# A transformer block in one kernel: rebuilt prologue, moved moments, group loop written out, padding tables placed later

### What does this kernel compute?

```python
x = x + tanh(g_xattn[0]) * attention(layernorm(x), ctx, ctx)      # 16 heads of 16
#   q, k, v = projections with bias; scores = (q k^T + skew(q Er^T)) / 4, causal, softmax, times v
x = x + tanh(g_ffn[0]) * ffn(layernorm(x))
#   scores = softmax(xt @ gate_w.T); idx = top_k(scores + gate_b, 2)   # 8 experts
#   y_e = swiglu((xt @ w1_e.T + b1_e) * (xt @ w3_e.T + b3_e)) @ w2_e.T + b2_e
#   out = sum over the two chosen experts of score * y_e, plus one shared expert of the same form
#   swiglu(h): g = min(h[::2], 7), l = clip(h[1::2], -7, 7); g * sigmoid(1.702 g) * (l + 1)
```

### What does the change do?

- Prologue. Nine blocks are turned around in seven PSUM banks instead of one, each with its own semaphores. Er is loaded once and repeated by GpSimd, where eight DMAs were; the q and k biases come in four DMAs of rows and are turned around on TensorE, where sixteen DMAs of single columns were. ScalarE copies Wq out, VectorE copies Wk out. The fills of V and PT move from VectorE to GpSimd. The first two placings of q, eight copies each on ScalarE, are shared out among VectorE, ScalarE and GpSimd. The projection of q for stage 1 comes ahead of v.
- Attention loop. The normalizing of the next batch's tiles and the moments of finished tiles, which stood at the ends of units, go between the scores of the heads.
- FFN. The loop of VectorE that normalizes groups of four tiles and copies them is written out. Three of the weight pieces of the seventh expert are turned around before the wait for the chosen experts; ScalarE's exponential comes one piece earlier. The tables of padding slots and of each tile's expert are made behind the first and third shared steps of VectorE, and GpSimd no longer waits for them before it scatters the first rows.

```diff
@@ -266,20 +280,17 @@
             xv = t.x_dram.rearrange("b (t p) d -> p (b t) d", p=P)
             sp.dma_start(X[:, 0:TB, :], xv[:, 0:TB, :]).then_inc(x_first, 16)
             for n, w in enumerate((t.Wq, t.Wk, t.Wv)):
-                sp.dma_start(w_in[:, n], w.rearrange("(k p) d -> p k d", p=P)).then_inc(w_loaded, 16)
+                if n == 1:
+                    sp.dma_start(er_rows[:, :, 0, :], t.Er.rearrange("(t p) d -> p t d", p=P)).then_inc(er_loaded, 16)
+                    sp.dma_start(low_rows[:], t.c_low_rows).then_inc(c_load, 16)
+                    for w2, src in enumerate((t.bq, t.bk)):
+                        for g in range(2):
+                            sp.dma_start(b_rows[:, w2, :, g, :], src.rearrange("(c h d) -> c h d", c=STAGES, h=HS)).then_inc(b_loaded, 16)
+                sp.dma_start(w_in[:, n], w.rearrange("(k p) d -> p k d", p=P)).then_inc(w_loaded[n], 16)
             sp.dma_start(ctx_first, t.ctx_dram[0].rearrange("(t p) d -> p t d", p=P)).then_inc(ctx_loaded, 16)
-            for r in range(P // DH):
-                sp.dma_start(er_in[:, :, r, :], t.Er.rearrange("(t p) d -> p t d", p=P)).then_inc(er_loaded, 16)
-            sp.dma_start(low_rows[:], t.c_low_rows).then_inc(c_load, 16)
             sp.dma_start(tanh_g[:, 0:1], t.g_xattn.rearrange("(a n) -> a n", a=1).broadcast_to([P, 1])).then_inc(c_load, 16)
             sp.dma_start(tanh_g[:, 1:2], t.g_ffn.rearrange("(a n) -> a n", a=1).broadcast_to([P, 1])).then_inc(c_load, 16)
-            for n, (dst, src) in enumerate(((bq, t.bq), (bk, t.bk))):
-                v = src.rearrange("(c h d) -> h d c", c=STAGES, h=HS)
-                for h in range(HS):
-                    for g in range(2):
-                        r = ROWS * h + DH * g
-                        sp.dma_start(dst[r:r + DH, :], v[h], allow_slow_non_contiguous=True).then_inc(b_loaded, 16)
-            sp.dma_start(bv[:], t.bv.rearrange("(a n) -> a n", a=1).broadcast_to([P, D])).then_inc(b_loaded, 16)
+            sp.dma_start(bv[:], t.bv.rearrange("(a n) -> a n", a=1).broadcast_to([P, D])).then_inc(bv_loaded, 16)
             sp.dma_start(X[:, TB:TILES, :], xv[:, TB:TILES, :]).then_inc(x_rest, 16)
 
 
@@ -301,7 +312,7 @@
                 store(0, u)
                 if u < LEAD - 1:
                     load(0, u)
-            sp.wait_ge(misc, PRE_NUMBER["er"])
+            sp.wait_ge(turned_mm, len(TURNED))
             sp.dma_start(t.consts[:], t.c_table).then_inc(t.const_in, 16)
             sp.dma_start(t.gate_in[:], t.gate_w).then_inc(t.gate_in_done, 16)
...
@@ -357,11 +368,26 @@
                 nc.gpsimd.affine_select(out=d, in_=d, compare_op=ALU.is_ge, fill=MASKED, base=0,
                                         pattern=[[0, HS], [-1, P]], channel_multiplier=1).then_inc(masked, 1)
 
-            for q in sum(qz, []):
+            for q in qz[0] + qz[1]:
                 nc.gpsimd.memset(q[:].bitcast(F32), 0.0).then_inc(q_zero, 1)
-            pool.wait_ge(q_zero, STAGES * HS)
+            pool.wait_ge(er_loaded, 16)
+            nc.gpsimd.tensor_copy(er_in, er_rows.broadcast_to([P, TB, P // DH, DH])).then_inc(er_spread, 1)
+            for q in qz[2] + qz[3]:
+                nc.gpsimd.memset(q[:].bitcast(F32), 0.0).then_inc(q_zero, 1)
+            for v in V:
+                nc.gpsimd.memset(v[:], 1.0).then_inc(ones_in, 1)
+            pool.wait_ge(ones_in, 2)
+            nc.gpsimd.memset(V[1][:, :, :, 0:DH], 0.0).then_inc(t_out, 1)
+            for pt in PT:
+                nc.gpsimd.memset(pt[:], 1.0).then_inc(t_out, 1)
             split_k(0, 0, PRE_NUMBER["k"])
             pool.wait_ge(k_split, 2)
+            pool.wait_ge(q_low, 2)
+            for h in range(HS):
+                r = slice(ROWS * h, ROWS * (h + 1))
+                o = slice((ROWS * h + P // 2) % P, (ROWS * h + P // 2) % P + ROWS)
+                nc.gpsimd.tensor_copy(qz[1][h][o, :], qs[r, :].bitcast(F32)).then_inc(q_other, 1)
+            pool.wait_ge(q_other, 2 * HS)
             mask(0, 1)
             mask(1, 1)
...
@@ -429,22 +450,33 @@
 
             act.wait_ge(ln_var, 1)
             nc.scalar.activation(rstd[:, 0:TB], var[:, 0:TB], ACT.Sqrt).then_inc(ln_root, 1)
-            evict("xnT0", 0, PRE_NUMBER["xnT0"])
-            evict("xnT1", 0, PRE_NUMBER["xnT1"])
+            act.wait_ge(turned_mm, TURNED.index("wq") + 1)
+            src = TURNED_BANK["wq"][:].rearrange("p (k n a d) -> p k n a d", k=KD, a=1, d=DH)
+            for k in range(KD):
+                nc.scalar.activation(wqT[:, k].rearrange("p c h g d -> p (c h) g d"),
+                                     src[:, k].broadcast_to([P, STAGES * HS, 2, DH]), ACT.Copy).then_inc(wq_out, 1)
+            act.wait_ge(turned_mm, TURNED.index("b") + 1)
+            nc.scalar.activation(b_qk[:], pM[:, 0:2 * STAGES], ACT.Copy).then_inc(b_out, 1)
+            for k in range(KD):
+                act.wait_ge(turned_mm, TURNED.index(f"xnT{k}") + 1)
+                nc.scalar.activation(xnT[:, k, :], TURNED_BANK[f"xnT{k}"][:], ACT.Copy).then_inc(xn_out, 1)
+            act.wait_ge(b_out, 1)
+            evict("q", 0, PRE_NUMBER["q0"])
+            act.wait_ge(q_zero, STAGES * HS)
+            act.wait_ge(q_low, 1)
+            for h in range(HS - 1):
+                place_other(h)
+            evict("xk", 0, PRE_NUMBER["k"], pO)
+            first_e(range(2))
+            evict("q", 1, PRE_NUMBER["q1"])
+            first_e(range(2, TB))
             act.wait_ge(c_load, 48)
             nc.scalar.activation(tanh_g[:], tanh_g[:], ACT.Tanh).then_inc(g_done, 1)
-            act.wait_ge(b_loaded, 16 * B_DMAS)
-            evict("q", 0, PRE_NUMBER["q0"])
-            act.wait_ge(q_zero, STAGES * HS)
-            place_both(0)
-            evict("xk", 0, PRE_NUMBER["k"])
-            first_e(range(TB))
-            evict("q", 1, PRE_NUMBER["q1"])
+            act.wait_ge(q_low, 2)
+            evict("q", 2, PRE_NUMBER["q2"], pO)
+            first_e(range(TB, LEAD))
             act.wait_ge(ln_var, 3)
             nc.scalar.activation(rstd[:, TB:], var[:, TB:], ACT.Sqrt).then_inc(ln_root, 1)
-            place_both(1)
-            evict("q", 2, PRE_NUMBER["q2"])
-            first_e(range(TB, LEAD))
             for h in range(HS - 1):
                 exponent(0, h, 0)
...
@@ -584,29 +614,41 @@
             inverse_roots(first, 0)
             for i in first:
                 normalize(i, i)
-            for n, wT in enumerate((wqT, wkT)):
-                dve.wait_ge(misc, n + 1)
-                src = pM[:].rearrange("p (k n d) -> p k n d", k=KD, d=DH)
-                for k in range(KD):
-                    for g in range(2):
-                        last = nc.vector.tensor_copy(wT[:, k, :, :, g, :].rearrange("p c h d -> p (c h) d"), src[:, k])
-                last.then_inc(misc_out, 1)
-            dve.wait_ge(misc, PRE_NUMBER["wv"])
-            nc.vector.tensor_copy(wvT[:], pM[:].rearrange("p (k n) -> p k n", k=KD)).then_inc(misc_out, 1)
-            evict("ctxT0", 0, PRE_NUMBER["ctxT0"])
-            evict("ctxT1", 0, PRE_NUMBER["ctxT1"])
-            dve.wait_ge(misc, PRE_NUMBER["er"])
-            nc.vector.tensor_copy(er[:], pM[:]).then_inc(er_split, 1)
+            dve.wait_ge(turned_mm, TURNED.index("er") + 1)
+            nc.vector.tensor_copy(er[:], TURNED_BANK["er"][:]).then_inc(er_split, 1)
             dve.wait_ge(er_split, 1)
-            nc.vector.tensor_tensor(er[LOWER, :], pM[LOWER, :], er[LOWER, :].bitcast(F32), ALU.subtract).then_inc(misc_out, 1)
+            nc.vector.tensor_tensor(er[LOWER, :], TURNED_BANK["er"][LOWER, :], er[LOWER, :].bitcast(F32), ALU.subtract).then_inc(er_out, 1)
+            src = TURNED_BANK["wk"][:].rearrange("p (k n a d) -> p k n a d", k=KD, a=1, d=DH)
+            for k in range(KD):
+                nc.vector.tensor_copy(wkT[:, k].rearrange("p c h g d -> p (c h) g d"),
+                                      src[:, k].broadcast_to([P, STAGES * HS, 2, DH])).then_inc(wk_out, 1)
+            for k in range(KD):
+                dve.wait_ge(turned_mm, TURNED.index(f"ctxT{k}") + 1)
+                nc.vector.tensor_copy(ctxT[:, k, :], TURNED_BANK[f"ctxT{k}"][:]).then_inc(ctx_out, 1)
             dve.wait_ge(c_load, 48)
             split_q(0, PRE_NUMBER["q0"])
+            dve.wait_ge(q_zero, HS)
+            dve.wait_ge(q_low, 1)
+            for h in range(HS):
+                r = slice(ROWS * h, ROWS * (h + 1))
+                nc.vector.tensor_copy(qz[0][h][r, :], qs[r, :].bitcast(F32)).then_inc(q_split, 1)
+            o = slice((ROWS * (HS - 1) + P // 2) % P, (ROWS * (HS - 1) + P // 2) % P + ROWS)
+            nc.vector.tensor_copy(qz[0][HS - 1][o, :], qs[r, :].bitcast(F32)).then_inc(q_other, 1)
+            dve.wait_ge(turned_mm, TURNED.index("wv") + 1)
+            nc.vector.tensor_copy(wvT[:], TURNED_BANK["wv"][:].rearrange("p (k n) -> p k n", k=KD)).then_inc(wv_out, 1)
+            split_q(1, PRE_NUMBER["q1"])
+            dve.wait_ge(q_zero, 2 * HS)
```

(188 more changed lines are left out.)

45 lines of the change are left out of this document (18 added, 27 removed).

### Where does the old version spend its time?

The page is one execution under the profiler, slowest core; times in us unless marked ns, Lnnn a source line. Parts: engine busy times, 40 slices in busy tenths (PEclk is TensorE's granted clock), DMA queues, the critical chain, the costliest instruction groups (busy, mean ns, idle before and its releaser), DMA issues. The chain is left out here.

```text
span 1303.1 us, 31386 instructions
## 1 busy us (share of the span) xinstructions
PE 1180.6 (91%) x8206; PEld 837.7 (64%) x8207; DVE 1036.3 (80%) x2817; ACT 695.6 (53%) x1449; POOL 595.1 (46%) x774
## 2 busy tenths in 40 slices
PE   3599999999989999999999788999999999999994
PEld 2377777787877877777777574555545555555552
DVE  4478888888888888888888658999977777777774
ACT  1767677676777767677776573333123333333331
POOL 2145555555554555555455200777323344333333
PEclk9789999999999999999999898999999999999997
DMA  6577686767767777777768672544833333333332
GB/s 171 160 256 257 244 289 234 281 250 265 261 241 272 260 268 250 267 242 263 271 234 296 205 233 74 145 132 135 188 72 56 55 54 56 56 56 53 56 55 26
DMA packets 105188, 235.88 MB, mean 181 GB/s; under 512 B 24536, under 2 KB 65248, under 8 KB 96704
## 3 DMA queue, kind: packets, MB, share of 16 engines
q1 hardware_dynamic: 89984, 211.23, 49.3%
q0 software_dynamic: 15168, 24.23, 9.7%
HBM read 124.43 MB, written 110.99 MB: 181 GB/s over the span
## 5 line engine op out<-in xcount | busy, mean ns | idle before, releaser
L411 ACT ACTIVATE S<-S,low 128x128 f32<-128x128 f32 (+3 forms) x515 | 289.5, 562 | 186.4 <-DVE low L534 179.8
L541 DVE COPY PT<-pT 128x512 f32<-128x512 f32 (+1 forms) x352 | 224.3, 637 | 70.4 <-PE pT L712 65.9
L1513 PE MATMUL ph<-W,xT 128*128 x568 | 268.5, 595 | 0.0
L534 DVE CUSTOM_DVE_ANT_0 S<-pK,R 128x128 f32<-128x128 f32 (+3 forms) x516 | 241.7, 478 | 4.6 <-issue 2.7
L704 PE MATMUL pK<-kz,qz 128*128 128x128 f32 (+3 forms) x516 | 198.9, 391 | 23.5 <-DVE low L534 23.0
L1062 POOL DMA_INDIRECT out_dram<-y_both,add_idx x71 | 118.0, 1662 | 204.0 <-DMA out_dram<-y_both,add_idx 185.6
L712 PE MATMUL pT<-ident,S 128*128 128x128 f32 x1280 | 203.8, 279 | 8.0 <-ACT S L411 4.8
L405 ACT ACTIVATE E<-pE 128x512 f32<-128x512 f32 (+1 forms) x364 | 199.1, 548 | 6.1 <-PE pE L698 4.4
L1231 DVE TENSOR_TENSOR u<-ph,B 128x512 f32<-128x512 f32 x206 | 139.9, 687 | 60.6 <-PE ph L1513 47.5
L712 PEld LDWEIGHTS pT<-ident,S 128*128 128x128 f32 x1280 | 146.6, 141 | 36.8 <-issue 20.6
L357 POOL TENSOR_SCALAR_AFFINE_SELECT R<-R 128x512 f32<-128x512 f32 x130 | 82.4, 634 | 168.2 <-DMA R<-rel 154.3
(11 more groups left out here) (173 smaller groups left out, 1855.1 us busy)
## 6 DMA issues: line engine op xcount, KB each, us to landing
rel<-E SPq DMA_DIRECT2D x33, 1024.0 KB, 4.8
R<-rel SPq DMA_DIRECT2D x33, 1024.0 KB, 5.6
rel<-E SPq DMA_DIRECT2D x33, 768.0 KB, 4.0
R<-rel SPq DMA_DIRECT2D x33, 768.0 KB, 6.6
rel<-E SPq DMA_DIRECT2D x33, 512.0 KB, 2.9
R<-rel SPq DMA_DIRECT2D x33, 512.0 KB, 4.9
scratch<-in_L_ffn_w_dram SPq DMA_DIRECT2D x40, 256.0 KB, 3.4
xrow<-slot_rows SPq DMA_DIRECT2D x71, 128.0 KB, 2.1
```

The lines of the kernel that those rows point to most:

```text
L411: nc.scalar.activation(s, s, ACT.Exp, bias=low[i][:, h:h + 1], scale=-1.0).then_inc(expd, 1)
L534: nc.vector.tensor_tensor_reduce(out=S[i][:, h, :], in0=pK[h % 2][:, 0:WIDTH[i]], in1=R[i][:, h, :], scale=-SCALE, scalar=-MASKED, op0=ALU ...
L541: nc.vector.tensor_copy(PT[n % 2][:, h:h + len(hs), 0:i + 1, :], place(n, h)[:, 0:len(hs) * (i + 1), :].rearrange("p (h j) q -> p h j q", ...
L1513: return nc.tensor.matmul(ph[k][:], rows, W13[:, e, c, at:at + F2], start=(c == 0), stop=(c == KD - 1))
```

### What were the times without the change?

| | us |
|---|---|
| time, median of 3 | 1304.37 (1303.28 to 1306.02) |
| profiled execution, its time | 1304.81 |
| profiled execution, its span | 1303.1 |
| busy: PE, DVE | 1180.6 (91%), 1036.3 (80%) |
| busy: ACT, POOL | 695.6 (53%), 595.1 (46%) |

### Faster or slower?

Change in run time: -1.7%.

The kernel after took 1281.54 us (median of 4, 1275.09 to 1282.20) against 1303.82 us (1300.75 to 1306.02) for the kernel before: the ratio is 0.9833, with a 95% interval of 0.9811 to 0.9856, and the medians differ by 22.3 us. The profiled execution has a span of 1280.2 us against 1303.1.

What follows compares the result with a forecast made beforehand. Taken as bounds: a serial prologue chain on one bank, then ScalarE; TensorE and VectorE together in the loop; a chain of adds in the last 71 steps. Gains 17 + 2 + 3 + 3 = 25 us, about 1279 us, range 1270 to 1289.

Steps and rivals of the forecast that it cites:

- A bank for each block, and no small loads ahead: Prologue: separate banks and loads not behind 24 small DMAs bring the first q projection from 28.70 to about 15 us.
- The queue: Prologue: loads no longer queue behind 24 small DMAs, part of bringing the first q projection to about 15 us.
- The chain of stores and reads stays: Into the loop: the 21.3 us chain remains, fifth store near 46 us, loop's steady state about 17 us earlier.
- Placings shared among the engines: Prologue: sharing ScalarE's placings brings the first relative scores from 40.13 to about 23 us, 17 us earlier.
- the second hold of ScalarE: Prologue: ScalarE's second eight placings held the fifth unit's relative scores until 61.39 us; removal gives perhaps a little over 17 us.
- The loop carries this to its end: Attention loop: the prologue's gain of about 17 us is carried through to the loop's end.
- Normalizing and moments inside the loop: Attention loop: normalizing and moments only change places, 2 us of gain.
- the forecast's way to the other side: Attention loop: additions between scores delay every head's score, 1 us in each of 32 stages, 32 us, about 1311 us.
- The group loop written out, 3 us: Start of the FFN: 3.00 us of issue at the loop that is written out goes.
- Weight pieces, exponential and tables, 3 us: FFN before shared steps: three of ten weight pieces and the tables leave the path, about 3 us together.
- the tables cost nothing later: Shared steps: moved tables cost nothing, as TensorE is busy 20.00 of 20 us against VectorE's 18.67.

### Why was the prediction right, and which of its steps were wrong?

The main cause of the measured gain is the prologue. With the new prologue alone the kernel took 1286.35 us against 1303.09, ratio 0.9873 (0.9836 to 0.9909), 16.7 of the whole 22.3 us. The forecast gave it 17 us and the whole change 25, and 1279 us against 1281.54 measured. That the total held is in part luck, as terms missed in both directions: by the traces the loop gave 4.7 us where 2 were forecast, the start of the FFN with its shared steps 2.0 where 6 were, and of the prologue's 16.0 us 14.0 were left one stage into the loop.

**A bank for each block, and no small loads ahead: right as a pair, wrong in the reasons.** The forecast put the first q projection at 15 us (16.59 measured, 28.70 before) and the first relative scores at 23 (24.43). It gave the evictions of the single bank as the reason that the projection began late. With the blocks turned one at a time again and all else new, the projection began at 22.20, 5.6 us of 12.1, and the kernel took 1284.35 us, ratio 0.9872. With Er's eight and the biases' sixteen DMAs put back it began at 18.83, 2.2 us of 12.1, and the kernel took 1286.00 us, ratio 0.9871. The change has 0.9833 (0.9811 to 0.9856), and both intervals (0.9843 to 0.9900 and 0.9852 to 0.9891) overlap it, so which of the two is worth more is not shown.

The queue, which the forecast blamed, is not what those 2.2 us came from. With the loads put back GpSimd has no copy of Er to wait for and starts its fills earlier, beside VectorE's layer norm: two of VectorE's instructions on 128x4 elements took 3.22 and 1.46 us there, against 0.73 and 0.55, and its normalizing began at 12.69 instead of 9.55 us. The queue shows later. The load of the other tiles of x, issued at 20.73 instead of 9.30 us, was in flight when the first scores were stored, and the read behind the first store was issued at 36.73 instead of 27.78 us. The forecast had no term for this collision, but it cost little: the stage between the first two copies of a stage's attention products took 21.43 us against 20.18 in four other kernels with the new prologue, so at most 1.3 us (in the change it took 23.74, with the gaps on entering the loop inside it). In the kernel before there was no such collision: the load had landed near 35.8 us, ahead of the first store at 41.88.

The rest of the 12.1 us was not tried alone. The trace before shows two more waits that the new prologue lacks: TensorE began the first block only when the third weight had landed (8.30 us against 6.25), and Wq's block was copied out behind VectorE's layer norm (12.68 us against 8.04, where ScalarE does it). Wv's block, 1.9 us, also stood ahead of the q projection.

**The chain of stores and reads stays: right in its length, wrong as what the loop waits for.** From the first to the fifth store it is 21.33 us, 25.73 to 47.06, against 41.88 to 63.20 before. But with the small loads put back the fifth store came at 57.12, 10.1 us later, and the first score only 2.3 us later, at 49.64. In the change the first score comes behind VectorE's moments of the other tiles, which end near 46.6 us. Before, it came behind ScalarE's eviction of the third q, which stood behind ScalarE's second eight placings (VectorE's next instruction is the first score, at 63.35):

```profile
62.69 0.75 DVE L527 SCALAR_TENSOR_TENSOR qs<-qhi,low_rows,xq 128x512 fp32r<-128x512 f32 x1 [7.15 <-ACT xq L398]
```

**Placings shared among the engines: wrong.** The forecast took ScalarE's eight placings as a hold on the first relative scores, and its second eight as a small further gain. With all sixteen back on ScalarE the kernel took 1277.89 us, no slower than the change. The first relative scores then began 10.0 us behind the start of the q projection (7.2 to 7.8 with the placings shared), but the first score 30.1 us behind it (29.9 to 30.8), since it waits for VectorE's moments and not for them. So the second hold of ScalarE, real before, was not removed by the sharing. In this run, as in the change, the second q projection stands ahead of v and began at 27.78 us, against 50.21 before; that this order is what removed the hold is likely, and it was not tried alone.

**"The loop carries this to its end": nearly.** The 16.0 us at the first score were 14.0 at the second copy of pO, VectorE's copy of a stage's attention products (76.44 us against 90.47). On entering the loop's code engines stand idle with nothing to wait for, which the profile calls issue. Waits of the kernel after between 47 and 77 us, and then one of the kernel before between 63 and 91 us (engine, line, what it waited for, us in total, times, longest):

```profile
ACT S L435 <- issue: 5.3, 1, 5.3
...
PEld pT L755 <- issue: 3.4, 3, 3.0
```

```profile
PEld pT L712 <- issue: 2.1, 3, 1.7
```

ScalarE had no such gap before, and TensorE a shorter one. From the first score to the second copy of pO the kernel before took 27.12 us and the change 29.09. With the same prologue it was 31.36 us with the old loop and FFN (gaps of 5.8 us on TensorE and 5.5 on ScalarE) and 31.24 with the tables made earlier in the FFN, and with the placings back on ScalarE 27.78. So 2 us more or less here cannot be laid to any one step of the change. Why the gaps differ was not settled.

**Normalizing and moments inside the loop: gain right, size wrong.** 2 us were forecast. The 30 stages between the second and the 32nd copy took 617.17 us against 621.89, and with the old loop behind the new prologue 622.60. So the forecast's way to the other side, a delay of every head's score worth up to 32 us, did not come true. The gain is all in the stage with the moments. Copies of pO around that stage of the third batch, before and then after:

```profile
277.58 0.69 DVE L547 COPY oT<-pO 128x512 f32<-128x512 f32 x1 [0.65 <-PE pO L731]
...
297.87 0.68 DVE L547 COPY oT<-pO 128x512 f32<-128x512 f32 x1
...
319.14 0.69 DVE L547 COPY oT<-pO 128x512 f32<-128x512 f32 x1 [0.48 <-PE pO L731]
```

```profile
262.42 0.69 DVE L584 COPY oT<-pO 128x512 f32<-128x512 f32 x1 [0.66 <-PE pO L774]
...
282.18 0.69 DVE L584 COPY oT<-pO 128x512 f32<-128x512 f32 x1 [0.66 <-PE pO L774]
...
303.46 0.69 DVE L584 COPY oT<-pO 128x512 f32<-128x512 f32 x1 [0.48 <-PE pO L774]
```

The stage with the moments goes from 20.29 to 19.76 us in this batch, and by 0.5 to 0.9 us in each of the eight, 4.8 in all; the next takes 21.27 and 21.28. The stage behind that is the one with the normalizing: 19.76 and 19.75 us. Moving that did nothing.

**The group loop written out, 3 us: wrong in size.** VectorE's 2.75 us without a reason at the loop's start are gone, but the stretch from the moments to the logits went only from 32.39 to 31.36 us: TensorE, busy 29.07 of those 31.36 us, takes the rest. Over all runs this stretch was 31.1 to 32.0 us with the loop written out and 32.4 and 33.5 without. A gap of 3.00 us in the chain of waits is not 3.00 us of time when the engine behind it has a backlog to catch up with.

**Weight pieces, exponential and tables, 3 us, and "the tables cost nothing later": the last wrong.** The stretch from the logits to the first shared addition shrank by 5.6 us, of which the tables are about 4.0 (before, VectorE made them from 795.74 to its first addition at 799.71). Of the other 1.6, the earlier exponential is 0.7 (VectorE's wait for it fell from 2.65 to 1.95 us), and the pieces turned ahead of the wait for the chosen experts are 0.9: VectorE's idle time before the counts' copy fell from 1.15 to 0.21 us, as the four matmuls that count ran at full clock. But the shared steps grew by 4.6 us, so that 1.0 of the 5.6 is left where 3 were forecast. The forecast read VectorE's 18.67 busy us of 20 as room. Starts of the minimum in successive shared steps of the kernel after:

```profile
780.01 0.29 DVE L1415 TENSOR_SCALAR g_lin<-u 128x256 f32<-128x256 f32 x1
...
786.45 0.29 DVE L1415 TENSOR_SCALAR g_lin<-u 128x256 f32<-128x256 f32 x1
...
791.00 0.30 DVE L1415 TENSOR_SCALAR g_lin<-u 128x256 f32<-128x256 f32 x1
...
796.89 0.29 DVE L1415 TENSOR_SCALAR g_lin<-u 128x256 f32<-128x256 f32 x1
```

A step is 4.5 us, and the two that carry a table are 6.44 and 5.89: 3.3 of the 4.0 us given back. With the tables made ahead of the first shared step again the kernel took 1280.14 us, the same as with the change. Another 2.7 us went in one step of 7.26 us, in which VectorE waited for GpSimd's scatter. That is not the tables' doing: with the old FFN behind the new prologue one step took 6.36 us, with the tables ahead of the first shared step none did, and with the blocks of the prologue turned one at a time none did either, though the tables were late there.

### What carries over to other kernels?

When a part of a change is put back to price a reason, look in its trace for the wait that moved: putting small loads back moved the first projection by 2.2 us, but through GpSimd's fills beside VectorE's layer norm and not through the queue. The end of a startup has its own last wait: here it was VectorE's moments, and a chain of stores that ended 10 us later moved the first score by only 2.3. Work moved behind the first step of a pipelined phase is free only if the engine that takes it has slack within one step; a busy share of 18.67 in 20 us on an engine in the step's cycle of dependences was no slack. Before sharing copies out among engines, ask whether what waits for them is on the path. And compare two traces of the same code before explaining a microsecond.

### What did the runs show of the hardware?

- VectorE's four normalizing instructions of 128x256 took 1.38 us in all (407 to 411 ns each) when GpSimd was quiet, and 2.62 to 3.52 us in six runs beside GpSimd's fills (685 to 1112 ns each in the change), so that an earlier start by 2.83 us came to nothing. One TENSOR_SCALAR on 128x4 elements took 0.17 us before and 3.22 us when GpSimd's fills followed each other beside it, longer than any one of the fills; the TENSOR_TENSOR instructions between took 0.16 us in both. The Trainium skill, "SBUF — State Buffer", section "SBUF: two separate sides", says that a GpSimd instruction and a VectorE instruction in a two-port performance mode, or with two SBUF inputs against a GpSimd instruction that reads SBUF, lock one shared pair of ports for the whole of an instruction, and that the other fully blocks. The traces agree with that in which instructions grew longer; that these ran in such a mode no trace shows.
- The same chain of four stores and four reads took 20.6 to 21.5 us in seven traces, and 29.4 us (27.71 to 57.12) with a 3584 KB load in flight at its start. The first store took 2.0 us to land in the change and 9.0 us beside the load.
- The granted clock of TensorE between the logits and the first shared step was 0.81 before (a mean of its levels of 1.2 and 2.4 GHz) and 1.00, all at 2.4 GHz, after. Before, TensorE waited 3.68 us for the chosen experts with no pieces left ahead of that wait, and the granted clock was 0.50, the level of 1.2 GHz, from 784 to 790 us; the four matmuls that count took 2.07 us at it, and 1.13 us at 1.00 in the change, where pieces fill most of this time. With the pieces as in the change and both tables made ahead of the first shared step it was 1.00 too.
- On entering the attention loop single engines stood idle with no releaser in the trace. The longest such gap was 3.5 to 6.7 us on GpSimd in all eight traces, 1.7 to 6.2 us on TensorE's weight loads, and on ScalarE none to speak of before and between none and 5.5 us with the new prologue. With the same prologue and the same loop (the change, and the change with both tables made ahead of the first shared step) that of the weight loads was 3.0 and 6.1 us.
